# Odd core's casts tied to their step, last down weights ahead of y, last row in halves

### Which function is being tuned?

```python
def attn(x, Wq, Wk, Wv, Wo):                 # x [4, 4096, 2048], 16 heads of 128
    q, k, v = (heads(x @ W) for W in (Wq, Wk, Wv))
    scores = einsum('bthd,bshd->bhts', q, k) * tril(ones(T, T))   # masked scores are 0, not -inf
    p = softmax(scores / T ** 0.5, axis=-1)
    return einsum('bhts,bshd->bthd', p, v).reshape(B, T, H * Dh) @ Wo

def ffn(x, gate_w, up_w, down_w, gate_s, up_s, down_s):           # 2048 -> 5632 -> 2048
    g, u = (x @ gate_w.T) * gate_s, (x @ up_w.T) * up_s
    return ((silu(g) * u) @ down_w.T) * down_s

x = x + layernorm(attn(layernorm(x), Wq, Wk, Wv, Wo))
x = x + layernorm(ffn(layernorm(x), gate_w, up_w, down_w, gate_s, up_s, down_s))
```

### What was edited?

On an odd core, a cast waits until the exponential of its own step is done, and in the eleven heads with combine units the third and fourth casts of a head move from steps 36 and 40 to 39 and 44. In the last down product, SyncE loads all weight slots of product 13 first and then rows 2 and up of the residual, where before loads of the two alternated. VectorE waits, ahead of the residual add of the last row but one, for the last row's deviation. The last row's normalisation, residual add and store are each done in two halves of 1024 columns. All but the casts' part applies to both kinds of core.

```diff
-                at += [h * self.nh + s for s in (8, 24, 36, 40)]
+                at += [h * self.nh + s for s in (8, 24, 39, 44)]
...
                 if q == 1:
                     whole(1, t)
+                    if b == last and t == nt - 1:
+                        E.wait_ge(S["rst"], nln)
                     if b == last and t > 0:
                         y_add(nt + t - 1)
...
+    def y_add_last(t):
+        for k in range(2):
+            f = c.fl[odd][:, t * 2048 + k * 1024:t * 2048 + (k + 1) * 1024]
+            E.wait_ge(S["fn"], 2 * K.foff[last] + t + 1 + k)
+            E.wait_ge(S[f"yl{t}"], 16)
+            E.tensor_tensor(f, f, c.ylast[odd][t][:, k * 1024:(k + 1) * 1024], op=ALU.add).then_inc(S["fa"], 1)
...
-    y_add(K.ffn[last] - 1)
+    y_add_last(K.ffn[last] - 1)
...
-        E.activation(f, f, AF.Identity, scale=c.rs[:, m:m + 1], bias=c.nm[:, m:m + 1]).then_inc(S["fn"], 1)
+        w = 1024 if t == K.ffn[last] - 1 else 2048
+        for k in range(0, 2048, w):
+            E.activation(f[:, k:k + w], f[:, k:k + w], AF.Identity, scale=c.rs[:, m:m + 1],
+                         bias=c.nm[:, m:m + 1]).then_inc(S["fn"], 1)
...
         if g in K.cast_at:
+            if odd:
+                E.wait_ge(S["edone"], g + 1)
             cast(K.cast_at[g])
...
             for j in range(6):
-                if n == 12 and b == last and j == 1:
-                    E.wait_ge(S["ff"], 8 * (2 * b + 1) + 8)
                 dw_free(b, n, j)
                 dw_load(b, n + 1, j)
...
-                if n == 12 and b == last and 1 <= j and j + 1 < tb:
-                    y_load(j + 1)
+            if n == 12 and b == last:
+                E.wait_ge(S["ff"], 8 * (2 * b + 1) + 8)
+                for t in range(2, tb):
+                    y_load(t)
...
-        elif tb == 8:
-            y_load(7)
     for t in range(K.ffn[last]):
         r = K.foff[last] + t
-        E.wait_ge(S["fa"], 2 * K.foff[last] + t + 1)
-        E.dma_start(out[r * 128:(r + 1) * 128, :], c.fl[odd][:, t * 2048:(t + 1) * 2048]).then_inc(S["fs"], 16)
-    E.wait_ge(S["fs"], 16 * K.ffn[last])
+        w = 1024 if t == K.ffn[last] - 1 else 2048
+        for k in range(0, 2048, w):
+            E.wait_ge(S["fa"], 2 * K.foff[last] + t + 1 + k // w)
+            E.dma_start(out[r * 128:(r + 1) * 128, k:k + w], c.fl[odd][:, t * 2048 + k:t * 2048 + k + w]).then_inc(S["fs"], 16)
+    E.wait_ge(S["fs"], 16 * (K.ffn[last] + 1))
```

### Where does the old version spend its time?

The page is one execution under the profiler, slowest core; times in us unless marked ns, Lnnn a source line. Parts: engine busy times, 40 slices in busy tenths (PEclk is TensorE's granted clock), DMA queues, the critical chain, the costliest instruction groups (busy, mean ns, idle before and its releaser), DMA issues.

```text
span 3451.7 us, 53638 instructions; the slowest of 8 cores (3362.5 to 3451.7 us)
## 1 busy us (share of the span) xinstructions
PE 3359.1 (97%) x17564; PEld 1669.2 (48%) x17564; DVE 2148.8 (62%) x2849; ACT 1306.8 (38%) x1702; POOL 352.1 (10%) x674
## 2 busy tenths in 40 slices
PE   6999999999999999999989999999999999999997
PEld 3454445555545555555534456666444444444443
DVE  3554427888878888877785766666446444443536
ACT  3441017777766777777762221111001222111001
POOL 1110001111111111111111211111000000000002
PEclk9999999999999999999999999999999999999998
DMA  7662148677776656576865569765787676554557
GB/s 188 189 175 59 43 92 104 139 130 139 134 128 137 137 136 141 133 142 104 103 160 196 186 220 279 250 225 214 236 270 225 226 226 201 153 153 150 152 152 273
DMA packets 223508, 578.25 MB, mean 168 GB/s; under 512 B 109760, under 2 KB 109760, under 8 KB 194752
## 3 DMA queue, kind: packets, MB, share of 16 engines
q1 hardware_dynamic: 130528, 402.74, 37.4%
q0 software_dynamic: 21984, 148.91, 24.0%
q10 hardware_dynamic: 70720, 23.08, 2.7%
HBM read 544.26 MB, written 210.76 MB: 219 GB/s over the span
## 4 chain that ended last, share of the span: by engine, by line
PE 91%; DMA 4%; DVE 2%; issue 1%; ACT 1%; POOL 0%; SPq 0%; DVEq 0%; ACTq 0%; POOLq 0%
PE ps L869 26%; PE ps L699 18%; PE ps L922 12%; PE ps L739 8%; PE ps L719 8%; PE ps L598 6%; PE ps L814 6%; PE ps L642 5%; DMA xs<-x 1%; DMA vh<-vscr 1%; DVE acc L1091 1%; PE ps L607 1%; DMA dw<-sdw 1%; DVE st L961 0%; DMA gw<-sgu 0%
## 5 line engine op out<-in xcount | busy, mean ns | idle before, releaser
L1606 ACT ACTIVATE P<-ps 128x1024 bf16<-128x1024 f32 (+2 forms) x752 | 738.9, 985 | 361.7 <-PE ps L719 285.3
L1091 DVE TENSOR_TENSOR acc<-acc,P 128x1024 f32<-128x1024 f32 (+4 forms) x752 | 744.2, 990 | 82.3 <-ACT P L1606 11.8
L699 PE MATMUL ps<-xT_o,wr_o 128*128 128x512 bf16 (+1 forms) x3072 | 750.1, 371 | 2.1
L869 PE MATMUL ps<-z,gw 128*128 128x512 bf16 x2464 | 532.1, 379 | 1.7 <-DMA gw<-sgu 1.7
L699 PEld LDWEIGHTS ps<-xT_o,wr_o 128*128 128x128 bf16 x3072 | 297.9, 98 | 311.5 <-issue 11.5
L739 PE MATMUL ps<-P,vh 128*128 128x512 bf16 (+1 forms) x1760 | 432.8, 340 | 9.2 <-POOL P L1861 8.7
L719 PE MATMUL ps<-qh_o,kh 128*128 128x512 bf16 (+1 forms) x1760 | 432.9, 340 | 5.1 <-ACT P L1606 4.5
L869 PEld LDWEIGHTS ps<-z,gw 128*128 128x128 bf16 x2464 | 241.0, 98 | 292.7 <-issue 2.2
L922 PE MATMUL ps<-dw,F 128*128 128x512 bf16 x1232 | 267.2, 379 | 0.5 <-DMA dw<-sdw 0.5
L739 PEld LDWEIGHTS ps<-P,vh 128*128 128x128 bf16 x1760 | 170.3, 98 | 175.3 <-issue 15.8
L1861 POOL TENSOR_SCALAR_AFFINE_SELECT P<-P 128x128 bf16<-128x128 bf16 x224 | 148.0, 685 | 1047.7 <-ACT P L1606 1047.5
(11 more groups left out here) (156 smaller groups left out, 2979.5 us busy)
## 6 DMA issues: line engine op xcount, KB each, us to landing
guc<-gu POOLq DMA_DIRECT2D x44, 1024.0 KB, 12.1
gr<-guc SPq DMA_DIRECT2D x44, 1024.0 KB, 7.9
gw<-sgu SPq DMA_DIRECT2D x88, 512.0 KB, 4.4
dw<-sdw SPq DMA_DIRECT2D x80, 512.0 KB, 5.0
sgu<-gs POOLq DMA_DIRECT2D x66, 512.0 KB, 5.6
gw<-guc SPq DMA_DIRECT2D x66, 512.0 KB, 5.0
xs<-x SPq DMA_DIRECT2D x30, 1024.0 KB, 5.8
dw<-dwc SPq DMA_DIRECT2D x60, 512.0 KB, 4.7
```

The source lines that it names most:

```text
L699: t = E.matmul(c.ps[:, b:b + w], c.wr[odd][n % 3][:, i * 128:(i + 1) * 128], xT[:, i, src:src + w], start=i == 0, stop=i == 15)
L869: t = E.matmul(c.ps[:, bk:bk + w].rearrange("p (t c) -> p t c", c=128), wt[:, gu * 1024 + k * 128:gu * 1024 + (k + 1) * 128], zf[:, k], st ...
L1091: E.tensor_tensor(c.acc[:, dst:dst + w], c.acc[:, dst:dst + w], P[:, src:src + w], op=ALU.add).then_inc(S["zs"], 1)
L1606: E.activation(c.P[g % 6][:, 0:nc], c.ps[:, b:b + nc], AF.Exp, scale=1.0 / 64.0).then_inc(S["edone"], 1)
```

### How fast was the old version?

| what | value |
|---|---|
| median of 3 runs (lowest, highest) | 3451.6 us (3450.45, 3501.71) |
| profiled execution, its own time | 3453.21 us |
| its span, slowest core | 3451.7 us (core 3) |
| spans of the odd cores 1, 3, 5, 7 | 3447.4, 3451.7, 3449.8, 3449.2 us |
| spans of the even cores 0, 2, 4, 6 | 3362.5, 3370.8, 3368.7, 3366.9 us |
| TensorE busy / VectorE / ScalarE / GpSimd, core 3 | 97% / 62% / 38% / 10% |
| GpSimd L1789 (first of three steps of a deviation), mean of 74 | 386 ns |
| landing of `dw<-sdw`, 512 KB, last 120 us, median | 5.4 us |
| landing of `out<-fl_o`, 1024 KB, last 120 us, median | 7.9 us |

### What did the forecast say?

The odd cores, bound by TensorE almost everywhere, were taken to set the time. 3451.6 - 4 (casts) - 1 (down weights) - 4.5 (tail) = 3442.1 us, range 3436 to 3449.

### Faster or slower?

About level: a run takes 0.21% less time than it did.

| | before | after |
|---|---|---|
| median of 20 runs | 3452.68 us | 3446.19 us |
| ratio, 95% interval | | 0.9979 [0.9971, 0.9987] |
| spans of cores 1, 3, 5, 7 (profiled) | 3447.4, 3451.7, 3449.8, 3449.2 us | 3435.1, 3440.6, 3440.7, 3436.1 us |
| profiled execution, its own time | 3453.21 us | 3442.28 us |

The kernel became 0.21% faster: 7.2 us of 3452.68, with 4.5 to 10.0 us inside the interval. The profiled pair differs by more, 11 us. Some executions have one die at a lower granted clock and take longer: medians of several executions are over all of them, ratios with their intervals and single times are of the others, and where a profile shows it on die 1 (experiments 2 and 5) only cores 1 and 3 are compared.

What follows compares the result with a forecast made beforehand.

Steps and rivals of the forecast that it cites:

- the stall: Attention, odd cores: two casts just ahead of the next V load make TensorE wait 6.8 us; spacing them gives -4 us.
- the last store: End of kernel: 1 MB took 8.5 us to the end; a 512 KB half should land some 2.5 us sooner.
- over 2% is out of reach: Whole kernel: only single stalls and the tail can be won; chance 0.01 for faster by over 2%.
- the bound by core 1: Attention: core 1 has no stall and a span 4.3 us below core 3's; beyond it nothing is gained.
- The casts would start 8 and 18 us behind the load: Attention: casts tied to steps 39 and 44, at some 1.8 us a step, start that far behind V's load.
- A later cast might hold up another load that TensorE needs: Likeliest slower case: projection weights queued behind casts, a 6.8 us stall in each of three heads, about 3466 us.
- Down weights first: Last down product: most of TensorE's 5.4 us wait goes, but VectorE sets what follows; counted as -1 us.
- Held-back add and halves: Tail: 1.9 us from the last row's deviation, 1.1 from halving the last add, less about 1 for the held-back add.
- The tail as a whole: Down weights at -1 us, and held-back add, halves and shorter last store together at -4.5 us.
- the sum of 9.5: Whole kernel: the terms -4 for casts, -1 for down weights and -4.5 for the tail, from 3451.6 to 3442.1 us.

Runs made afterwards that it cites:

- experiments 2 and 5: 2: the kernel after with the casts put back, 3448.39 us; 5: the kernel before with V's load held until after the pair of casts, 3498.36 us.
- the four other profiled kernels: Kernel before with: casts' part alone, 3444.38 us; V's load three steps later, 3448.0; two casts moved, no wait, 3443.3; those plus V's load held, 3441.74.

### Why was the prediction right about the stall and wrong about the last store?

The prediction gave 3442.1 us (9.5 us less); the kernel gained 7.2 us [4.5, 10.0]. The main cause is the casts: with their part alone no load of V stalled TensorE and the kernel gained 3.4 us (0.7 us more to 7.2 us less inside the interval), where the rest of the change shortened the tail by 1.2 to 2.4 us. GpSimd issued two casts of an odd core together, just beside the load of the next head's V. Where the pair was ahead, even by 0.4 us, the load landed after 23 to 26 us in place of 5 to 9, and TensorE waited 5.0 to 6.8 us once on three of the four odd cores. After the change no load of V on an odd core took over 8 us in those heads, and the last score product starts at 1792.5 to 1795.0 us on all four, where it had been 1793.2 to 1801.9. With the load held until the pair was out, in each of the eleven heads, every such load took 14.3 to 23.6 us and cores 1 and 3 took 27 to 40 us longer than with only one cast ahead of it; with one cast it took 8.1 to 15.9 us and nothing stalled.

Point by point:

- **The odd cores and TensorE bound the kernel, so over 2% is out of reach.** Right: the odd cores end at 3435.1 to 3440.7 us, the even ones by 3360.9.
- **Two casts ahead of the V load cause the stall, and spacing them removes it; worth 4 us, bounded by the odd core that had none.** Right in mechanism, and the size came near: attention on the slowest odd core ends its scores 6.9 us sooner (1801.9 to 1795.0), and with the casts' part alone the kernel took 3444.38 us beside 3447.35 us, ratio 0.999 [0.9979, 1.0002]. Two things were missing from the sum, and that it came near is partly luck. The stall was priced at its 6.8 us of waiting, but on core 3 it cost 9.4 us, as the granted clock fell to half and stayed there until about 6 us after the matmuls had resumed. And the bound by core 1 was taken from one execution: its span fell too, by 12.3 us, and in the executions behind the ratio it ranges, in the kernel after, from 3433.5 to 3449.2 us, more than the 4.3 us between the two cores.
- **The casts would start 8 and 18 us behind the load.** Wrong: in that head of core 3 they start 2.2 and 11.9 us behind it, and over the eleven heads of the four odd cores the first starts 2.2 to 7.5 us behind. The load stands at step 33 in its engine's program, but waits there for a store, and in fact goes out about step 37. The margin is far thinner than I thought. It was enough, and with one cast ahead of the load there was still no stall.
- **A later cast might hold up another load that TensorE needs.** It did not: before the projection products (L699), whose weights come by the casts' queue, TensorE was idle for 2.1 us in all before and 2.0 us after (core 3).
- **Down weights first: TensorE gains most of 5.4 us, the end only 1 us, as VectorE sets what follows.** Right. TensorE's wait fell to 1.7 us, and its last matmul ends 26.5 us after the first residual add in place of 32.1 (core 3). Part of these 5.6 us is clock: before, the granted clock was 0.50 from 3412 to 3418 us, behind the waits; after, it was 1.00 in that stretch of the work. The last row's statistics come 35.6 us after that add in place of 36.1 on core 3, and on the four odd cores 0.5 to 1.5 us sooner, 1.1 in the mean, so that much reached the end in this pair (in the four other profiled kernels with the old order they come after 35.4 to 37.5 us, 36.0 in the mean). The rest of TensorE's 5.6 us went into VectorE's queue. Core 3 before, then after, at these products (window, length, busy us and count of TensorE, its weight loads, VectorE, ScalarE and GpSimd, granted clock, DMA share, GB/s):

```profile
3412.00:3414.00 2.00, 0.08 (x1) 0.11 (x2) 1.90 (x4) 0.00 (x0) 0.00 (x0) 0.50 0.98 382
3414.00:3418.00 4.00, 4.00 (x10) 1.35 (x10) 4.00 (x2) 0.00 (x0) 0.00 (x0) 0.50 1.01 412
```

```profile
3404.00:3408.00 4.00, 4.00 (x20) 1.84 (x19) 4.00 (x3) 0.00 (x0) 0.00 (x0) 1.00 1.02 424
```

- **Held-back add and halves: 1.9 and 1.1, less 1 for the add that moves in between.** Right: from the last statistics to the last add it is 6.3 us in place of 8.1, 1.8 us less for 2.0 foretold.
- **The last store is 2.5 us shorter, being half the size.** This step failed. From the last add to the end it is 9.1 us in place of 8.6 on core 3, so 0.5 us longer (also in the mean of the odd cores). The 2.5 us match the difference between the median landings of 1 MB stores and of 512 KB loads in the last 120 us before (7.9 and 5.4 us), but the last 1 MB store itself had landed in 5.2 us, and the half store after it took the same 5.2 us. I also priced the half store as if it had the DMA engines to itself. But the held-back add hands over its row's 1 MB at 3429.2, just ahead of the two halves; before, that row's store was out 5.9 us ahead of the last. Landing of core 3's last store before, then after, and its windows after (the last two columns are DMA share and GB/s):

```profile
DMA to landing us min/median/max: 5.2/5.2/5.2
```

```profile
DMA to landing us min/median/max: 5.2/5.2/5.2
```

```profile
3424.00:3432.00 8.00, 0.00 (x0) 0.00 (x0) 5.55 (x6) 4.46 (x3) 1.20 (x4) 0.50 0.89 370
3432.00:3434.00 2.00, 0.00 (x0) 0.00 (x0) 0.00 (x0) 0.00 (x0) 0.00 (x0) 0.50 1.01 412
3434.00:3436.00 2.00, 0.00 (x0) 0.00 (x0) 0.00 (x0) 0.00 (x0) 0.00 (x0) 0.50 0.69 268
3436.00:3438.00 2.00, 0.00 (x0) 0.00 (x0) 0.00 (x0) 0.00 (x0) 0.00 (x0) 0.50 0.03 12
```

The engines run full at some 400 GB/s until past 3435, since 2 MB were handed over between 3429.2 and 3431.6, which is 5.2 us of transfer at that rate. Then come 5 us with almost no traffic, in the kernel before as well (8 GB/s from 3447 to 3449, end at 3451.7). Halving the last piece can shorten neither; the halves with the add left in its old place were not tried.

The tail as a whole is 2.4 us shorter (mean over the odd cores, from the first residual add to the end: 53.4 to 51.0), where 5.5 was foretold; against the mean of 52.2 us that the old tail took in the four other profiled kernels it is 1.2 us. With 3 us too much on the last store, the sum of 9.5 becomes 6.5, near the 7.2 measured. The 11 us of the profiled pair's slowest core fall where the change is: on core 3 it is 9.4 us at the last score product, nothing in the 1593 us between the first output product and the first residual add (1593.2 and 1593.3), and 1.7 us in the tail. Over all executions the gain is smaller, as single cores scatter where nothing was changed: in that same stretch core 1 took 1596.2 us before and 1587.3 after, and core 5 1591.5 and 1592.9.

That VectorE's add holds up GpSimd's small steps was read from the rows (2.14 us against a mean of 0.39), and the change removed it (0.22 us). By the Trainium skill, page "GPSIMD Engine Reference", section "Specifications", GpSimd shares its SBUF interfaces with VectorE and contends with instructions that have two SBUF inputs, as this add has; the trace agrees.

What stays open: what the casts' part and the tail's part gave apart, in the kernel's time. The casts' part alone gave 3.4 us with zero inside the interval, and a single execution with the tail's part alone took 3448.39 us beside 3447.35. Open too is what share the wait for the exponential has. With the two casts moved and no wait, the scores end at 1792.8 to 1795.1 us with no stall, the same as with it, so no gain of the wait's own is shown.

### What carries over to other kernels?

When one load of many is late, look not at its queue alone but at what the other queues were given in the microsecond before; if the late ones are those that came second, space the bulk transfers out rather than move the load. Price a gain per core, and take no more than the distance to the next slowest core, measured over several executions, as here one core alone scattered by more than that distance. Before halving a last transfer, add up all bytes handed over in the last few microseconds: here they filled the engines, and a last piece of half the size landed no sooner.

### What did the runs show of the hardware?

- A rival of a few tenths of a microsecond decided 15 to 20 us: with the first of two casts 0.4 us ahead the load of V took 24.8 us, with the load 0.12 us ahead of both it took 8.3 us. The DMA engines looked busy all the while (82% of the late 20 us), but moved 107 GB/s, against 225 GB/s in the 7 us of the same load after the change.
- One cast ahead of the load gives 8.1 to 15.9 us, a pair 14.3 to 23.6 us (26.2 at most in the kernel before), none ahead 5 to 9 us: the delay grows with the casts already waiting. A cast packet of 32 KB held a DMA engine for 4.7 us, a packet of 8 KB of the load for 0.49 us.
- A stall of 6.8 us cost 9.4 us: the granted clock was 0.50 from 1006 to 1014 us, though matmuls had resumed at 1009.3, and 1.00 again from 1016.
- After the last store's data had moved, 5 us passed before the span's end, with or without the halves.
